# A matrix combination split between two stages, and 16 more merged tiles in the distance stage

## The edit

Two more taps are merged in every second turn of four filters: the centre tap (4) takes in the one above it (1), for 16 more merged tiles, so that the distance stage has 268 steps with 80 merges. Of the four pieces of the matrices, only the first two are combined in the distance stage, at wider distances. The other half is combined in the application, as four pieces of 512 elements a partition: VectorE's 28 combination steps and ScalarE's 12 cuts stand between their copies of the first six sets, at most one at the end of each run. GpSimd issues the loads of the candidates, the stores of the parts and the loads of the second half's matrices. A half of the matrices is now every second half of each slot's columns, so the rows for the inverse transform no longer land in their place by the load: they land in one of three buffers, and GpSimd copies them into place (`place_rows`). The constant of the plan for a ScalarE tile goes from 1.42 to 1.40.

```diff
+MORE_MERGES = {2: (4, 1)}
-STEPS_PER_TURN = TURN * TAPS - len(MERGES)
-STEPS = PER_GROUP // TURN * STEPS_PER_TURN
-ACT_TILE, DVE_TILE, DVE_MERGE = 1.42, 0.93, 1.70
+STEPS = sum(TURN * TAPS - len(MERGES) - i % 2 * len(MORE_MERGES) for i in range(PER_GROUP // TURN))
+ACT_TILE, DVE_TILE, DVE_MERGE = 1.40, 0.93, 1.70
...
-        base, merged = MERGES.get((g + j) % TURN, (None, None))
+        merges = MERGES | MORE_MERGES if j // TURN % 2 else MERGES
+        base, merged = merges.get((g + j) % TURN, (None, None))
...
-MATRIX_AT = {10: 0, 12: 1, 14: 2, 18: 3, 20: 4, 34: 5, 50: 6}
-CUT_AT = {24: 0, 40: 1, 56: 2}
+MATRIX_AT = {10: 0, 24: 1, 40: 2, 56: 3, 72: 4, 92: 5, 112: 6}
+CUT_AT = {76: 0, 96: 1, 116: 2}
+EARLY_PIECES = PIECES // HALVES
 PIECE_STEPS = STEPS // PIECES
+MATRIX_PERIOD = STEPS // EARLY_PIECES
+LATE_PIECES = 4
+LATE = MP // HALVES // LATE_PIECES
...
 def load_matrices(eng, dram, mat, mat_in, h):
-    per = SLOTS // HALVES
+    own = slice(h * MP // HALVES, (h + 1) * MP // HALVES)
     for odd in range(2):
         for s in range(SLOTS):
-            eng.dma_start(mat[s:128:SLOTS, odd].rearrange("k (q e) d -> k q (e d)", q=per),
-                          dram["mat_parts"][h * per:(h + 1) * per, :, MAT_PART[s], odd].rearrange("q k c -> k q c")).then_inc(mat_in[odd], 16)
+            eng.dma_start(mat[s:128:SLOTS, odd].rearrange("k (q e) d -> k q (e d)", q=SLOTS),
+                          dram["mat_parts"][:, :, MAT_PART[s], odd, own].rearrange("q k c -> k q c")).then_inc(mat_in[odd], 16)
...
-def load_rows(eng, dram, ys, h, s, rows_in):
+def load_rows(eng, dram, rows_at, h, s, rows_in, copied):
+    k = row_index(h, s)
+    to, landed = rows_at[k % len(rows_at)], rows_in[k % len(rows_at)]
+    if k >= len(rows_at):
+        eng.wait_ge(copied, k - len(rows_at) + 1)
...
-        eng.dma_start(ys[r * count:(r + 1) * count, s, :, half], rows[r]).then_inc(rows_in[s], 16)
+        eng.dma_start(to[r * count:(r + 1) * count], rows[r]).then_inc(landed, 16)
+
+def place_rows(eng, ys, rows_at, h, s, rows_in, copied):
+    k = row_index(h, s)
+    used = rows_used(s)
+    eng.wait_ge(rows_in[k % len(rows_at)], 32 * (k // len(rows_at) + 1))
+    out = ys[0:used, s].rearrange("p w (q h e) -> p w q h e", h=HALVES, e=EH // SLOTS)[:, :, :, h]
+    eng.tensor_copy(out, rows_at[k % len(rows_at)][0:used].rearrange("p w (q e) -> p w q e", q=SLOTS)).then_inc(copied, 1)
...
+    BETWEEN = ((4, 8, 12, 16, 20), (3, 9, 13, 17, 21))
...
         @block.sync
         def _(sp):
-            load_matrices(sp, dram, mat[1], mat_in[1], 1)
...
+        @block.gpsimd
+        def _(pool):
+            def load_candidates(i):
+                pool.dma_start(cand[i % 2][:], dram["mat"][:, :, :, late(i)]).then_inc(cand_in[i % 2], 16)
+            for i in range(2):
+                load_candidates(i)
+            for i in range(LATE_PIECES):
+                if i + 2 < LATE_PIECES:
+                    pool.wait_ge(combined, MATRIX_STEPS * i + N_OPT)
+                    load_candidates(i + 2)
+                pool.wait_ge(cut, 3 * (i + 1))
+                pool.dma_start(dram["mat_parts"].rearrange("q k s a c -> (q k) s a c")[:, :, :, late(i)], mpart[:]).then_inc(parts_stored, 16)
+                if i in (1, 2):
+                    place_rows(pool, ys, rows_at, 0, i - 1, rows_in, copied)
+            pool.wait_ge(parts_stored, 16 * LATE_PIECES)
+            load_matrices(pool, dram, mat[1], mat_in[1], 1)
+            for h in range(HALVES):
+                for group in range(ROW_SETS):
+                    if h or group >= 2:
+                        place_rows(pool, ys, rows_at, h, group, rows_in, copied)
...
+        def combine(dve, c):
+            i, step = divmod(c, MATRIX_STEPS)
+            own = cand[i % 2]
+            if step == 0:
+                dve.wait_ge(cand_in[i % 2], 16 * (i // 2 + 1))
+            if c:
+                dve.wait_ge(combined, c)
+            flat = total[:].rearrange("p a c -> p (a c)")
+            if step == 0:
+                v = dve.tensor_scalar(total[:], own[:, 0], wts[:, 0:1], None, ALU.mult)
+            elif step < N_OPT:
+                v = dve.scalar_tensor_tensor(flat, own[:, step].rearrange("p a c -> p (a c)"), wts[:, step:step + 1], flat, ALU.mult, ALU.add)
+            elif step == N_OPT:
+                if i:
+                    dve.wait_ge(cut, 3 * i)
+                dve.tensor_tensor(ab[:, 0], total[:, 0], total[:, 1], ALU.add)
+                v = dve.tensor_tensor(ab[:, 1], total[:, 0], total[:, 1], ALU.subtract)
+            else:
+                part = step - N_OPT - 1
+                dve.wait_ge(cut, 3 * i + part + 1)
+                v = dve.tensor_tensor(ab[:], ab[:], mpart[:, part], ALU.subtract)
+            v.then_inc(combined, 1)
+
+        def cut_part(act, c):
+            i, step = divmod(c, MATRIX_STEPS)
+            if step < N_OPT:
+                return
+            part = step - N_OPT
+            act.wait_ge(combined, c + 1)
+            if i and part == 0:
+                act.wait_ge(parts_stored, 16 * i)
+            act.activation(mpart[:, part], ab[:], ACT.Copy).then_inc(cut, 1)
...
             for s in range(CHUNKS - 1):
-                pe.wait_ge(rows_in[s], 16 * 2 * HALVES)
+                pe.wait_ge(copied, row_index(HALVES - 1, s) + 1)
...
                     if s + 1 < SETS:
                         matrices(s + 1, q)
+                    if q in BETWEEN[mine]:
+                        c = len(RUNS) * s + BETWEEN[mine].index(q)
+                        if c < MATRIX_STEPS * LATE_PIECES:
+                            between(eng, c)
```

More of the change, by code:

```diff
@@ L410, in _ @@
             sp.dma_start(phi[:], dram["phi"]).then_inc(phi_in, 16)
-            for piece in range(PIECES):
+            for piece in range(EARLY_PIECES):
                 part = slice(piece * PIECE, (piece + 1) * PIECE)
@@ L429, in _ @@
             sp.wait_ge(set_free, BOX_DONE)
-            sp.wait_ge(parts_stored, 16 * PIECES)
+            sp.wait_ge(parts_stored, 16 * EARLY_PIECES)
             sp.wait_ge(hats_in, 16 * SLOTS)
@@ L460, in _ @@
             for n, tiles in enumerate(DISTANCE_STEPS):
-                piece, at = divmod(n, PIECE_STEPS)
+                piece, at = divmod(n, MATRIX_PERIOD)
                 if at in CUT_AT:
@@ L907, in stored, with row_index @@
     return 16 * QUAD * (i + 1 + (i >= NS - 1))
-def load_rows(eng, dram, ys, h, s, rows_in):
+def row_index(h, s):
+    return h * ROW_SETS + s
+def load_rows(eng, dram, rows_at, h, s, rows_in, copied):
[3 more added lines that the diff above has]
+        eng.wait_ge(copied, k - len(rows_at) + 1)
     units, singles = kept_rows(dram, h)
-    half = slice(h * EH, (h + 1) * EH)
     if s < CHUNKS:
@@ L942, in inverse_matmul, with spectral_apply @@
     return pe.matmul(inv[2 * k + p][:, 0:HALF], ys[0:used, s, B * p + k], idft[0:used, s, p], start=(s == 0), stop=(s == CHUNKS))
-def spectral_apply(nc, dram, gp, hats, mat, mat_in, tab, tab_out, ys, yc, idft, rows_in, idft_in, w, bias, w_in,
+def spectral_apply(nc, dram, gp, wts, hats, mat, mat_in, tab, tab_out, ys, yc, idft, copied, idft_in, w, bias, w_in,
                    gate, gate_in, w1a, w1b, w1_in):
@@ L966, in spectral_apply @@
         y_out, units_out, singles_out = m.sems("y_out units_out singles_out")
+        rows_in = m.sems("rows_in0 rows_in1 rows_in2")
+        cand_in = m.sems("cand_in0 cand_in1")
+        combined, cut, parts_stored = m.sems("combined cut parts_stored")
+        rows_at = [m.at(f"rows{i}", [128, 2 * B, EH], AT_PX + 5120 + 1024 * i) for i in range(3)]
+        cand = [m.at(f"cand{i}", [128, N_OPT, 2, LATE], AT_R2 + 8192 * i) for i in range(2)]
+        total = m.at("total", [128, 2, LATE], AT_R2 + 16384)
+        ab = m.at("ab", [128, 2, LATE], AT_R2 + 18432)
+        mpart = m.at("mpart", [128, 3, 2, LATE], AT_R2 + 20480, BF16)
         uc_in = m.sems("uc_in0 uc_in1")
@@ L975, in _ @@
         def _(sp):
-            load_matrices(sp, dram, mat[1], mat_in[1], 1)
+            sp.wait_ge(tab_out, 16 * NS)
             for dst, name in zip(gate, ("gate_w", "gate_b")):
                 sp.dma_start(dst, dram[name]).then_inc(gate_in, 16)
-            sp.wait_ge(tab_out, 16 * NS)
             sp.dma_start(w[:], dram["w_conv"]).then_inc(w_in, 16)
@@ L986, in _ @@
                     for group in DONE_AFTER[n]:
-                        load_rows(sp, dram, ys, h, group, rows_in)
+                        load_rows(sp, dram, rows_at, h, group, rows_in, copied)
                 if i == NS:
@@ L1000, in _ @@
                     sp.wait_ge(units_out, 16 * QUAD)
-                    load_rows(sp, dram, ys, HALVES - 1, CHUNKS - 1, rows_in)
+                    load_rows(sp, dram, rows_at, HALVES - 1, CHUNKS - 1, rows_in, copied)
                     sp.wait_ge(singles_out, 16 * QUAD)
-                    load_rows(sp, dram, ys, HALVES - 1, CHUNKS, rows_in)
+                    load_rows(sp, dram, rows_at, HALVES - 1, CHUNKS, rows_in, copied)
```

(20 more changed lines are left out.)

## The program it belongs to

```python
# layer 0, convolution: negative L1 distance of every patch to every filter
neg_l1 = -sum_k |Wc[f, k] - P[b, k, l]|          # k over 128 channels x 9 taps
# layer 0, mixer: candidate i works on the first T // (1, 2, 4, 8)[i] tokens
U_plus, U_minus = _stu_conv(phi, u, 8192)        # 16 spectral filters
out = einsum('btkd,k,kde->bte', U_plus, s, Mpp[i]) + einsum('btkd,k,kde->bte', U_minus, s, Mpm[i])
weights = y_hard - y_soft + y_soft               # over the 4 candidates
result = sum_i weights[i] * out_i
# layer 1: 3x3 convolution, then a gated mixture of 64 experts
```

## Baseline

| | |
|---|---|
| median of 3 runs | 1121.62 us (1120.42 to 1213.64) |
| the profiled execution | 1121.11 us, its span 1119.1 us |
| spans of the cores | 1111.5 to 1119.1 us |
| TensorE busy | 1071.4 us (96%) |
| VectorE busy | 894.6 us (80%) |
| ScalarE busy | 864.6 us (77%) |
| GpSimd busy | 9.4 us (1%) |
| VectorE, in 40 slices | 6999999999999999999999999953666666623311 |
| ScalarE, in 40 slices | 5999999999999999999999999952466565610210 |

### Its profile

One profiled execution on the slowest core, in us unless ns is written; L12 is line 12 of the kernel. 1 busy time (PEld: TensorE's weight loads), 2 busy tenths in 40 slices (PEclk: granted clock), 3 DMA queues, 4 the chain that ended last, 5 costly groups with the idle time before them and its releaser, 6 DMA issues. The chain is left out here.

```text
span 1119.1 us, 27902 instructions; the slowest of 8 cores (1111.5 to 1119.1 us)
## 1 busy us (share of the span) xinstructions
PE 1071.4 (96%) x12601; PEld 599.4 (54%) x12601; DVE 894.6 (80%) x1077; ACT 864.6 (77%) x805; POOL 9.4 (1%) x112
## 2 busy tenths in 40 slices
PE   7998989999999999999999999988999999999896
PEld 4554546554554544545564445555566666655542
DVE  6999999999999999999999999953666666623311
ACT  5999999999999999999999999952466565610210
POOL 2000000000000000000000000000000000000010
PEclk8999999999999999999999999998999999999998
DMA  6000000300001300000400000460962253139976
GB/s 176 2 24 23 2 1 30 101 2 1 2 2 30 77 2 1 2 2 1 105 2 2 1 2 2 109 163 26 248 145 85 57 141 88 45 105 327 344 268 226
DMA packets 34478, 83.14 MB, mean 74 GB/s; under 512 B 16212, under 2 KB 20662, under 8 KB 32342
## 3 DMA queue, kind: packets, MB, share of 16 engines
q1 hardware_dynamic: 33944, 80.95, 25.3%
q10 hardware_dynamic: 416, 0.42, 0.1%
HBM read 70.68 MB, written 10.67 MB: 73 GB/s over the span
## 5 line engine op out<-in xcount | busy, mean ns | idle before, releaser
L719 PE MATMUL a_acc<-a_diff,a_selectors 128*32 128x378 f32 (+3 forms) x8704 | 696.1, 479 | 17.6 <-ACT a_diff L490 9.1
L490 ACT ACTIVATE a_diff<-s_fp,a_neg 128x1512 f32<-128x1512 f32 (+2 forms) x388 | 551.2, 2469 | 4.0 <-PE a_acc L719 4.0
L719 PEld LDWEIGHTS a_acc<-a_diff,a_selectors 128*32 128x32 f32 x8704 | 370.0, 110 | 341.5 <-issue 207.9
L625 DVE TENSOR_SCALAR a_diff<-a_z,a_w 128x1458 f32<-128x1458 f32 (+2 forms) x532 | 494.3, 995 | 9.4 <-PE a_acc L719 8.6
L1091 DVE COPY bm_gf<-g_gp 128x480 f32<-128x480 f32 (+3 forms) x220 | 125.2, 613 | 65.0 <-PE g_gp L1024 65.0
L1118 ACT ACTIVATE bm_gf<-g_gp 128x480 f32<-128x480 f32 (+1 forms) x220 | 112.4, 563 | 82.3 <-PE g_gp L1024 82.3
L490 ACT ACTIVATE a_diff<-a_z,a_neg 128x1512 f32<-128x1512 f32 (+2 forms) x104 | 150.7, 1538 | 6.0 <-DVE a_z L306 4.2
L637 DVE SCALAR_TENSOR_TENSOR a_diff<-a_z,a_w,a_diff 128x1512 f32<-128x1512 f32 x64 | 114.7, 1793 | 0.7
L1024 PEld LDWEIGHTS g_gp<-k_hats,k_mat 128*128 128x128 bf16 x1280 | 84.6, 98 | 42.9 <-DVE bm_gf L1091 21.8
L1051 PE MATMUL bm_yp<-bm_gf,k_tab 128*32 128x256 f32 x1568 | 106.4, 385 | 0.7 <-issue 0.7
L1024 PE MATMUL g_gp<-k_hats,k_mat 128*128 128x160 bf16 (+1 forms) x1280 | 104.9, 232 | 1.8 <-PEq L737 1.5
(11 more groups left out here) (223 smaller groups left out, 390.3 us busy)
## 6 DMA issues: line engine op xcount, KB each, us to landing
k_w1a<-in_w SPq DMA_DIRECT2D x10, 2048.0 KB, 20.8
a_cand<-in_mat SPq DMA_DIRECT2D x4, 2048.0 KB, 15.7
k_mat<-scratch_mat_parts SPq DMA_DIRECT2D x32, 256.0 KB, 11.2
k_tab<-scratch_utab SPq DMA_DIRECT2D x6, 960.0 KB, 6.2
k_w1b<-in_w SPq DMA_DIRECT2D x2, 2048.0 KB, 46.3
k_w2a<-in_w SPq DMA_DIRECT2D x2, 2048.0 KB, 48.3
scratch_utab<-k_tab SPq DMA_DIRECT2D x4, 960.0 KB, 9.7
scratch_mat_parts<-a_mpart SPq DMA_DIRECT2D x4, 768.0 KB, 5.9
```

Of the source, the lines that this page charges most:

```text
L490: act.activation(placed(n, g, t), image(t, source), ACT.Relu, bias=neg[:, t.j, t.tap, g:g + 1]).then_inc(act_tile, 1)
L625: dve.tensor_scalar(placed(n, g, t), image(t), scalar, None, ALU.max).then_inc(dve_tile, 1)
L719: mm = pe.matmul(to, selectors[:, t.j * PER_GROUP:(t.j + 1) * PER_GROUP], at, start=(n == 0), stop=(n == STEPS - 1), skip_group_check=True)
```

## Measured

The edit hardly moved the run time (+0.29%).

The changed kernel took 1126.23 us (median of 19 runs, 1123.62 to 1191.59), the kernel before 1123.88 us beside it. The ratio of the others is 1.0029, with a 95% interval of 1.0018 to 1.0039: a small loss, where the forecast was a small gain.

The account below looks back on a forecast made before the run. The prediction took VectorE's and ScalarE's joint work to bound the distance stage and TensorE to pace the application; -7 + 2.5 + 1.5 = -3 us gave 1118.5 us, between 1110 and 1129 us.

Parts of the forecast that it names:

- 7 off the distance stage: Distance stage: 11 us less VectorE work, shared by VectorE and ScalarE, makes the stage 7 us shorter.
- 2.5 and 1.5 us back in the application and behind it: Application: 2.5 us lost to cuts delaying bank copies; before the inverse transform: some 1.5 us for GpSimd's placing of rows.
- strongest way to lose: Application: late combination steps starve TensorE's banks, 0.5 us in each of 28 runs; late matrices cost 5 us; about 1135 us.
- The price of a cut, "1.86 us": Distance stage: a cut costs ScalarE 1.86 us, so 6 fewer save 11 us, worth 7 us of VectorE's time.
- spread over both engines: Distance stage: 11 us of saved VectorE work, divided by 1 + 0.93 / 1.42 across VectorE and ScalarE, gives 7 us less.
- The merges: Distance stage, VectorE: 16 more merges at 1.79 us add 29 us, against 16 tiles fewer, 15 us.
- TensorE's 10 us less: Distance stage: TensorE loses 4 steps of about 2.5 us, 10 us, and so doesn't stand in the way.
- The steps and cuts in VectorE's and ScalarE's gaps: Application: 18 us of half-size steps and 11 us of cuts mostly fit waits for TensorE; delayed copies cost 2.5 us.
- GpSimd's placing: Between the last rows' load and the inverse transform: placing them adds some 1.5 us.

## Looking back

### Why the prediction was wrong

The forecast was 3 us less (7 off the distance stage, 2.5 and 1.5 us back in the application and behind it). The kernel became 0.29% slower, some 3 us more. The time stayed inside the range of 1110 to 1129 us, but the direction was wrong, and two steps of the reasoning each missed by about 7 us.

**The main cause** of the slower kernel is a wait of VectorE for one load, for which the prediction had no term. VectorE's first combination step in the application stands after its second copy for the first set, and needs 1 MB of candidates whose load is issued only when the stage begins. On core 5 the load was issued at 789.65 us and the step started at 804.12 us. VectorE waited 7.19 us, the copies behind the step came late, TensorE was idle for 5.72 us, and its clock fell to the lower level for the first products after it. The first of the application's 20 sets took 17.3 us in place of 10.0 us, averaged over the cores. With that load issued in the stage before, or with the steps placed four runs (8 us) later, it took 10.0 us, with the same work. With the steps later, and nothing else changed, the kernel took 1120.4 us beside 1121.0 us of the kernel before: the loss was gone. With the load earlier it took 1124.1 us beside 1121.0: that load, still in flight, held up the end of its own stage by 2.5 us, and on seven of eight cores the first products after it ran at half the clock. The prediction did name late steps as its strongest way to lose, but as steps that fall into their gaps too late in each of 28 runs; the loss lay in one load ahead of one step. The Trainium skill (DMA: Bandwidth & Descriptors, Rules for kernel authors) advises to issue a DMA early, compute, and wait for it late; the trace agrees: with 14.5 us from issue to use and only 7.2 us of VectorE's copies (13) before the step, the rest was waited for.

**The second cause** is that the distance stage gave 0.3 us (720.65 to 720.33) where 7 were forecast. Two steps of that term failed.

- *The sizes.* The price of a cut, "1.86 us", divides the busy time of a group by its count. The timeline shows what a cut takes from ScalarE (kernel before):

```profile
706.47 3.30 ACT L468 ACTIVATE a_mpart<-a_ab 128x1024 bf16<-128x1024 f32 x1
707.41 7.82 ACT L490 ACTIVATE a_diff<-s_fp,a_neg 128x1458 f32<-128x1458 f32 x4
```

  This one is recorded with 3.30 us, but the next instruction starts 0.94 us after it. Six cuts less are 5.7 us, not 11. Counted in this way, from one end to the next, a ScalarE tile is 1.40 us, a merge 1.73 us, a plain VectorE tile 0.91 us and seven combination steps 7.7 us. The joint work falls by 15.4 us of steps and 16 x 0.91 = 14.6 us of tiles and rises by 27.6 us of merges and 0.7 us of their larger first tiles, on VectorE; ScalarE's 5.7 us are worth 3.7 of VectorE's. Together that is 5.4 us less, or 5.4 / (1 + 0.91 / 1.40) = 3.3 us of the stage if both engines share it.
- *The sharing.* The saved work was "spread over both engines", which took for granted that the plan would share it so. Its price of a ScalarE tile went from 1.42 to 1.40 us, and ScalarE got 496 tiles in place of 492: 4 x 1.40 = 5.6 us more, against 5.7 us of cuts less. ScalarE set the stage's pace, and its load didn't change. With the plan's price back at 1.42 us alone, which gives ScalarE 492 tiles again, the stage took 717.1 us, 3.6 less than before the change and near the 3.3 us of the corrected sum.

**The merges** were counted as 16 more against 16 tiles, and their price was right in size (1.79 forecast, 1.73 measured). What the sum hid is that they work against the rest of the change: TensorE's 10 us less are no gain (the forecast counted none), and the merges add 13.7 us of VectorE work. With the half of the matrices moved but without the merges the stage took 712.8 us, and the kernel 0.9973 of the time before (0.9959 to 0.9988). The 4.3 us between that and 717.1 us are what the merges cost. That is less than the 8.3 us that 13.7 us of VectorE work make when shared by both engines; with four steps more TensorE is itself close to full (164.00 of 164 us busy in one stretch without the merges), which would explain the rest and was not tested by itself.

**The steps and cuts in VectorE's and ScalarE's gaps**: 2.5 us were forecast for the copies that they hold up. Where the first set had no wait, it took 10.0 us with them as without them; sets three to six took 40.4 us in place of 39.9. The term is 0.5 to 1 us, so the gaps hold the work even better than was said.

**GpSimd's placing** of the last rows: 1.5 us were forecast, 0.0 measured (29.4 us from the inverse's first product to the convolution, before and after). A placing takes 0.40 us, and on core 5 the last was over at 1004.8 us, before TensorE took up the last rows at 1008.75 us:

```profile
1004.41 0.39 POOL L942 COPY k_ys<-bm_rows 16x256 f32<-16x256 f32 x1 [1.84 <-DMA bm_rows<-scratch_yt]
1008.75 3.72 PE L964 MATMUL g_gp<-k_idft,k_ys 128*128 128x392 f32 x10 [0.30 <-PEq L983]
```

**The second set** became 1.4 us shorter (11.6 to 10.2), which nobody forecast. In the kernel before, on seven of eight cores it was 0.8 to 4.9 us longer than 10.0, with a stop of TensorE of 0.3 to 3.0 us that the profile puts down to "issue", while the second half's 16 loads were in flight; the change moves them to a later time. That they cause the stop was not tested.

The sum by measured terms, averaged over the cores of the profiled executions, is -0.3 (distance), +7.3 (first set), -1.4 (second set), +0.5 (sets three to six): about +6 us. The timed ratio gives +3.3, and the profiled execution of the changed kernel was 2.7 us longer than the mean of its runs. The wait isn't equally long in each execution: the first set took 11.8 to 18.3 us on single cores of the three kernels that keep it. And the time from the convolution to the end, whose code is the same in all, was between 94.5 and 98.8 us. How much of the difference each explains stays open.

### What to carry to other kernels

When work is moved into the gaps of a later stage, its first input needs its own look: ask when the load can be issued at the earliest, when the first instruction that needs it stands in an in-order engine, and what stands behind that instruction. In a stage that a plan balances over two engines, count what the fullest engine gets after the change, tile by tile; joint work that is saved is worth nothing until the plan gives it to that engine. Where records overlap, price an instruction by the distance from one start or end to the next, not by its recorded length or its group's busy time over the count.

### What the runs showed of the hardware

- In the changed kernel a stop of TensorE of 3.3 to 6.6 us came with a granted clock of 0.50 for 6.8 us on each of the 8 cores; on core 5 the first 12 products after it took 1.78 in place of 1.00 us, and the set grew by 1.5 to 2.7 us more than the stop. In the three kernels that keep the wait the clock fell on 21 of 24 cores. On the other three (stops of 1.6, 1.8 and 3.2 us) the set grew by only 0.2 us more than the stop.
- A ScalarE instruction can be recorded with 3.30 us while the next one starts 0.94 us after it.
- A stage did not end for any engine while a load issued by GpSimd in it was in flight, although nothing in the stage used the data: with the 1 MB load issued near the end of the stage, the first product of the next one started 0.37 us after the landing on each of the 8 cores, and 2.5 us later than without the load.
- While 16 loads of 256 KB were in flight, stores of results landed 11.1 to 15.2 us after their issue, against 1.9 us for most stores before (seen with the combination steps placed four runs later, on all 8 cores; the cause wasn't isolated).
